# LayerNorm 3's sum from the pass that makes x1 and its squares from ScalarE's accumulator, with new order lists

### What does this kernel compute?

```python
h = layernorm(x) * (1 + ca) + sa                 # LayerNorm 1, x is [32, 512, 256]
q = elu(h Wq Wq2 + b) + 1;  k = elu(h Wk Wk2 + b) + 1;  v = h Wv Wv2 + b     # 16 heads of 16
o = (v @ (k^T q)) / (sum(q * k) + 1e-6)
y = h + o Wo + bo
x1 = x + ga * (gamma * (y - mean(y)) * rsqrt(var(y) + 1e-3) + beta)          # LayerNorm 2 inside
h2 = layernorm(x1) * (1 + cb) + sb               # LayerNorm 3: the one that is changed
g, u = fp4(h2) fp4(Wgate)^T, fp4(h2) fp4(Wup)^T  # fp4: blocks of 16 rounded to the E2M1 grid
out = x1 + gb * (fp4(silu(g) * u) fp4(Wdown)^T)
```

### Which lines change?

The pass that makes x1 also accumulates each row's sum. ScalarE makes minus the mean from it (`x1_sum`), squares x1 with that as bias while its accumulator adds up the squares (`x1_join`), and makes variance plus epsilon from the result. `bn_stats` and `bn_aggr` over x1 are gone. All five order lists are new; of them the beginning of TensorE's and of ScalarE's is shown, the rest differs in the same manner.

```diff
     "scalar": """
-        set_c w_size:0:0 stats_join:0:0 norm:0:0 norm:0:1 norm:0:2 set_qk norm:0:3 w_size:0:1 turn_h:0:0 w_size:0:2
-        set_rows project_qk:0:0 project_qk:0:1 split_rows project_qk:0:2 set_v project_qk:0:3 w_size:0:3 w_turn:0:0
...
+        set_c w_size:0:0 stats_join:0:0 norm:0:0 norm:0:1 norm:0:2 norm:0:3 set_qk w_size:0:1 turn_h:0:0 set_rows
+        w_size:0:2 project_qk:0:0 project_qk:0:1 project_qk:0:2 project_qk:0:3 w_size:0:3 split_rows w_turn:0:0 set_v
...
     "tensor": """
-        set_c set_qk turn_h:0:0 set_qk_row set_rows project_qk:0:0 project_qk:0:1 project_qk:0:2 set_v project_qk:0:3
-        set_bv states:0:0 w_turn:0:0 fold_v:0:0 w_turn:0:1 turn_r:0:0 attend:0:0 attend:0:1 project_o:0:0 project_o:0:1
-        project_o:0:2 project_o:0:3 turn_h:1:0 w_turn:0:2 hold:0:0 w_turn:0:3 project_qk:1:0 project_qk:1:1
-        project_qk:1:2 project_qk:1:3 hold:0:1 w_turn:0:4 states:1:0 w_turn:0:5 fold_v:1:0 turn_tail:-:0.0 turn_r:1:0
...
+        set_c set_qk turn_h:0:0 hold:0:0 set_qk_row set_rows set_v project_qk:0:0 project_qk:0:1 set_bv project_qk:0:2
+        project_qk:0:3 w_turn:0:0 states:0:0 hold:0:1 fold_v:0:0 turn_r:0:0 attend:0:0 attend:0:1 w_turn:0:1 w_turn:0:2
+        project_o:0:0 project_o:0:1 w_turn:0:3 project_o:0:2 project_o:0:3 turn_h:1:0 w_turn:0:4 project_qk:1:0
+        project_qk:1:1 project_qk:1:2 project_qk:1:3 w_turn:0:5 states:1:0 turn_tail:-:0.0 fold_v:1:0 gate_up:0:0.0
...
@@ -224,8 +224,9 @@
         ve2, rstd2 = (sb(n, [P, T]) for n in ("ve2", "rstd2"))
         s_f = sb("s_f", [P, KC, P])
         xb = sb("xb", [P, T, D])
-        stat3 = sb("stat3", [P, T, 6])
-        mv3 = sb("mv3", [P, T, 2])
+        sum3 = sb("sum3", [P, T])
+        dev3 = sb("dev3", [P, T])
+        unused3 = sb("unused3", [P, 2, D])
         ve3, nm3, rstd3, nmr3 = (sb(n, [P, T]) for n in ("ve3", "nm3", "rstd3", "nmr3"))
 
 
@@ -336,8 +337,8 @@
             xb_ready hT_mm hT_hi_ready hT_lo_ready qk_mm e_ready f_ready prod_ready qks_ready qks_e_ready
             qks_r_ready r_sp_ready s_mm s_ready rT_mm rT_ready wvs_mm bvs_mm wvs_hi_ready wvs_lo_ready bvs_ready
             o_mm o_ready y_mm bn2_ready mv2_ready ve2_ready rstd2_ready
-            u_ready x1_ready kept kept_late bn3_ready
-            mv3_ready ve3_ready nm3_ready rstd3_ready nmr3_ready norm3_ready h2m_ready h2_ready xq_m_ready
+            u_ready x1_ready kept kept_late dev3_ready
+            ve3_ready nm3_ready rstd3_ready nmr3_ready norm3_ready h2m_ready h2_ready xq_m_ready
             xq_ds_ready xq_r_ready xq_v_ready xq_a_ready xq_t_ready xq_g_ready xq_ready tail_mm tail_hi_ready
             tail_lo_ready gate_mm up_mm sg_ready hh_ready hq_m_ready hq_ds_ready hq_r_ready hq_v_ready
             hq_a_ready hq_t_ready hq_g_ready hq_ready hqT_mm hqT_ready tail_h_ready dn_mm f_o_ready out_ready
@@ -695,8 +696,26 @@
                 act.activation(ve2[:, cols], mv2[:, cols, 1], ACT.Identity,
                                bias=eps_ln[:, 1:2]).then_inc(S["ve2_ready"], 1)
 
+            def x1_sum(b, pair):
+
+                cols = slice(2 * pair, 2 * pair + 2)
+                reached(act, "x1_ready", b, T, 2 * pair + 1)
+                reached(act, "nmr3_ready", b, 2, pair, 2)
+                act.activation(nm3[:, cols], sum3[:, cols], ACT.Copy, scale=-1.0 / D).then_inc(S["nm3_ready"], 1)
+
             def x1_join(b, pair):
-                moments(b, 3, mv3, ve3, nm3, eps_ln[:, 0:1], 2, pair)
+
+                cols = slice(2 * pair, 2 * pair + 2)
+                reached(act, "nm3_ready", b, 2, pair)
+                reached(act, "ve3_ready", b, 2, pair, 2)
+                for t in (2 * pair, 2 * pair + 1):
+                    reached(act, "dev3_ready", b, T, t, 2)
+                    act.activation(unused3[:, t % 2], x1[:, t], ACT.Square, bias=nm3[:, t:t + 1],
+                                   accum_out=dev3[:, t:t + 1]).then_inc(S["dev3_ready"], 1)
+                reached(act, "dev3_ready", b, T, 2 * pair + 1)
+                reached(act, "rstd3_ready", b, 2, pair, 2)
+                act.activation(ve3[:, cols], dev3[:, cols], ACT.Identity, bias=eps_ln[:, 0:1],
+                               scale=1.0 / D).then_inc(S["ve3_ready"], 1)
 
             def set_c(*_):
 
@@ -869,7 +888,7 @@
                 spread_r=spread_r, turn_r=turn_r, fold_v=fold_v, keep=keep,
                 keep_late=keep_late, modulate=modulate, x_size=x_size, turn_tail=turn_tail,
                 gate_up=gate_up, h_size=h_size, turn_hidden=turn_hidden, stats_join=stats_join, y_join=y_join,
-                x1_join=x1_join))
+                x1_sum=x1_sum, x1_join=x1_join))
 
         @block.vector
         def _(dve):
@@ -1107,22 +1126,12 @@
                 reached(dve, "rstd2_ready", b, 2, pair)
                 reached(dve, "norm3_ready", b, T, tiles[1], T)
                 reached(dve, "kept", b, 1, 0, 1)
+                reached(dve, "nm3_ready", b, 2, pair, 2)
                 for t in tiles:
                     reached(dve, "u_ready", b, T, t)
                     reached(dve, "xb_ready", b, T, t)
                     dve.scalar_tensor_tensor(x1[:, t], y_u[:, t], rstd2[:, t:t + 1], xb[:, t], ALU.mult,
-                                             ALU.add).then_inc(S["x1_ready"], 1)
-
-            def x1_stats(b, pair):
-
-                tiles = (2 * pair, 2 * pair + 1)
-                reached(dve, "mv3_ready", b, T, tiles[1], T)
-                for t in tiles:
-                    reached(dve, "x1_ready", b, T, t)
-                    dve.bn_stats(stat3[:, t], x1[:, t]).then_inc(S["bn3_ready"], 1)
-
-            def x1_means(b, pair):
-                means(b, 3, stat3, mv3, 2, pair)
+                                             ALU.add, accum_out=sum3[:, t:t + 1]).then_inc(S["x1_ready"], 1)
 
             def x_max(b, t):
 
@@ -1234,11 +1243,11 @@
                 set_v=set_v, set_bv=set_bv, split_rows=split_rows, w_scale=w_scale, w_step=w_step, w_grid=w_grid,
                 w_turn=w_turn, stats=stats, turn_h=turn_h, project_qk=project_qk,
                 sum_heads=sum_heads, invert_qk=invert_qk, states=states, fold_v=fold_v, fold_v_low=fold_v_low,
-                attend=attend, y_gain=y_gain, y_add=y_add, y_stats=y_stats, x1_stats=x1_stats,
+                attend=attend, y_gain=y_gain, y_add=y_add, y_stats=y_stats, 
                 x_max=x_max, x_scale=x_scale, x_invert=x_invert, x_step=x_step, x_grid=x_grid,
                 turn_tail=turn_tail, gate_up=gate_up, h_max=h_max, h_scale=h_scale, h_invert=h_invert, h_step=h_step,
                 h_grid=h_grid, residual=residual,
-                set_sa=set_sa, stats_means=stats_means, y_means=y_means, x1_means=x1_means, w_max=w_max,
+                set_sa=set_sa, stats_means=stats_means, y_means=y_means, w_max=w_max,
                 w_invert=w_invert, guard_qk=guard_qk, split_qk_row=split_qk_row, split_qk_row_low=split_qk_row_low))
 
         @block.tensor
```

More of the change, by code:

```diff
@@ L37 @@
     "sync": """
-        store_rows spread:0:0 shift:0:3 spread:1:0 spread_gb shift:1:3 spread:2:0 shift:2:3 residual:0:1 spread:3:0
-        residual:0:3 residual:1:1 residual:1:3 residual:2:3 residual:2:1 residual:3:2 residual:3:1 residual:3:3""",
+        store_rows spread:0:0 shift:0:3 spread:1:0 spread_gb shift:1:3 spread:2:0 shift:2:3 spread:3:0 residual:0:1
+        residual:0:3 residual:1:3 residual:1:1 residual:2:3 residual:2:1 residual:3:2 residual:3:1 residual:3:3""",
     "gpsimd": """
-        w_fit:0:0 stats:0:0 w_fit:0:1 w_fill:0:0 w_fit:0:2 w_fill:0:1 set_rows project_qk:0:0 project_qk:0:1 w_fit:0:3
@@ L42 @@
[L42 to L56, removed]
@@ L57 @@
-        h_fit:3:3.1 h_fill:3:3.0 h_fill:3:3.1 residual:3:1 residual:3:2 residual:3:3""",
-    "scalar": """
-        set_c w_size:0:0 stats_join:0:0 norm:0:0 norm:0:1 norm:0:2 set_qk norm:0:3 w_size:0:1 turn_h:0:0 w_size:0:2
-        set_rows project_qk:0:0 project_qk:0:1 split_rows project_qk:0:2 set_v project_qk:0:3 w_size:0:3 w_turn:0:0
[L61 to L83, removed]
@@ L126 @@
-    "tensor": """
-        set_c set_qk turn_h:0:0 set_qk_row set_rows project_qk:0:0 project_qk:0:1 project_qk:0:2 set_v project_qk:0:3
-        set_bv states:0:0 w_turn:0:0 fold_v:0:0 w_turn:0:1 turn_r:0:0 attend:0:0 attend:0:1 project_o:0:0 project_o:0:1
-        project_o:0:2 project_o:0:3 turn_h:1:0 w_turn:0:2 hold:0:0 w_turn:0:3 project_qk:1:0 project_qk:1:1
-        project_qk:1:2 project_qk:1:3 hold:0:1 w_turn:0:4 states:1:0 w_turn:0:5 fold_v:1:0 turn_tail:-:0.0 turn_r:1:0
-        attend:1:0 gate_up:0:0.0 attend:1:1 gate_up:0:0.1 turn_tail:-:0.1 project_o:1:0 project_o:1:1 project_o:1:2
-        project_o:1:3 turn_h:2:0 gate_up:0:1.0 turn_hidden:0:0 gate_up:0:1.1 project_qk:2:0 project_qk:2:1
-        turn_tail:0.0:0.2 project_qk:2:2 down:0:0.1 project_qk:2:3 gate_up:0:2.0 down:0:0.0 turn_hidden:0:1 states:2:0
-        turn_tail:0.1:0.3 gate_up:0:2.1 fold_v:2:0 down:0:1.1 gate_up:0:3.0 attend:2:0 turn_r:2:0 gate_up:0:3.1
```

(98 more changed lines are left out.)

59 lines of the change are left out of this document (18 added, 41 removed).

### What does the profiler show before the change?

The page is one execution under the profiler, slowest core; times in us unless marked ns, Lnnn a source line. Parts: engine busy times, 40 slices in busy tenths (PEclk is TensorE's granted clock), DMA queues, the critical chain, the costliest instruction groups (busy, mean ns, idle before and its releaser), DMA issues. The chain is left out here.

```text
span 252.9 us, 4495 instructions; the slowest of 8 cores (250.3 to 252.9 us)
## 1 busy us (share of the span) xinstructions
PE 238.4 (94%) x1410; PEld 208.9 (83%) x1410; DVE 201.7 (80%) x438; ACT 125.6 (50%) x253; POOL 168.8 (67%) x197
## 2 busy tenths in 40 slices
...
DMA packets 4599, 12.98 MB, mean 51 GB/s; under 512 B 728, under 2 KB 1496, under 8 KB 4320
## 3 DMA queue, kind: packets, MB, share of 16 engines
...
## 5 line engine op out<-in xcount | busy, mean ns | idle before, releaser
L1249 PE MATMUL bank<-wgu_hi,tailT_hi 128*128 128x352 f32 x128 | 44.0, 344 | 0.9 <-ACT tailT_hi L842 0.9
L1249 PE MATMUL bank<-wgu_lo,tailT_hi 128*128 128x352 f32 x128 | 41.2, 322 | 0.0
L1249 PE MATMUL bank<-wgu_hi,tailT_lo 128*128 128x352 f32 x128 | 41.2, 322 | 0.0
L657 POOL TENSOR_TENSOR hq<-hq_t,hq_ds 128x704 f32<-128x704 f32 (+1 forms) x17 | 22.8, 1340 | 24.7 <-DVE hq_t L1220 24.6
L1524 PE MATMUL bank<-wdn,hqT 128*128 128x256 f32 x128 | 30.2, 379 | 0.0
L648 POOL TENSOR_TENSOR hq_v<-hh,hq_r 128x704 f32<-128x704 f32 (+1 forms) x17 | 23.0, 1356 | 10.6 <-DVE hq_r L1206 10.6
L1524 PEld LDWEIGHTS bank<-wdn,hqT 128*128 128x128 f32 x128 | 23.9, 190 | 2.9
L1249 PEld LDWEIGHTS bank<-wgu_hi,tailT_hi 128*128 128x128 f32 x128 | 24.0, 188 | 2.1 <-ACT tailT_hi L842 1.1
L850 ACT ACTIVATE sg<-bank 128x352 f32<-128x352 f32 x32 | 14.8, 461 | 20.4 <-PE bank L1249 20.2
L1249 PEld LDWEIGHTS bank<-wgu_lo,tailT_hi 128*128 128x128 f32 x128 | 24.1, 188 | 0.5
L1249 PEld LDWEIGHTS bank<-wgu_hi,tailT_lo 128*128 128x128 f32 x128 | 24.1, 188 | 0.0
...
## 6 DMA issues: line engine op xcount, KB each, us to landing
...
```

Of the source, the lines that this page charges most:

```text
L657: pool.tensor_tensor(blocks(hq[:, t % 2, c]), blocks(hq_g[:, c]), spread(hq_ds[:, t % 2, g]), ALU.mult).then_inc(S["hq_ready"], 1)
L1249: last = pe.matmul(out_, a, w, start=n == 0, stop=n == len(pairs) - 1)
```

### How long did it take before?

| | before |
|---|---|
| median of 3 runs | 254.31 us (253.77 to 254.86) |
| the profiled execution | 254.67 us, span of its slowest core 252.9 us |
| TensorE matmul | 238.4 us busy, 94% |
| TensorE weight load | 208.9 us, 83% |
| VectorE | 201.7 us, 80%, 438 instructions |
| GpSimd | 168.8 us, 67% |
| ScalarE | 125.6 us, 50%, 253 instructions |
| spans of the cores | 250.3 to 252.9 us, mean granted clock 0.986 to 0.993 |

### What did the forecast say?

TensorE, busy in 94% of the span, was taken as the bound. 1.6 us for the early stretch, 0.7 us for other waits ahead of 82 us and 0.2 us later gave 2.5 us off: 251.8 us, between 249.0 and 255.0.

### What happened to the run time?

New time over old: 1.008, so slower.

| | before | after |
|---|---|---|
| median | 254.09 us (253.77 to 254.86, 6 runs) | 256.54 us (255.64 to 262.64, 6 runs) |
| ratio | | 1.008, 95% interval 1.0046 to 1.0113 |
| the profiled execution | 254.67 us | 256.05 us, span of its slowest core 254.3 us |
| VectorE busy | 201.7 us | 200.9 us |
| ScalarE busy | 125.6 us | 133.1 us |

The kernel became slower by 0.8% where a gain of 1% was forecast.

What follows compares the result with a forecast made beforehand.

Steps and rivals of the forecast that it cites:

- against 50% busy: ScalarE, LayerNorm 3: gains 16 squaring passes of about 0.60 us, 9.6 us, while busy half the time.
- on TensorE's path in the dense stretch: TensorE, almost never idle between 82 and 246 us: the new statistics work does not delay it; worth 0 to 0.5 us.
- The chain to x2n stays about as long.: LayerNorm 3, per pair of tiles: 0.74 + 0.25 + 0.30 us go, 0.2 + 1.2 + 0.3 us come.
- VectorE loses 9.0 us and gets back some 1 us: VectorE, x1: 16 passes and 16 aggregations go, 9.0 us; the added sum may give back some 1 us.
- If the clock then holds, up to 3.4 us come back: TensorE, about 21.3 to 28.1 us: earlier xn tiles and filler may avoid 1.2 GHz; 1.6 us taken.
- other waits ahead of 82 us: TensorE before its dense stretch: the new lists shorten further waits, 0.7 us off.
- what VectorE's chain to the projections keeps: Early stretch: an unsized deduction from the up to 3.4 us, for VectorE's work ahead of the projections.
- The wait for xn that was to go: TensorE, early: a 1.6 us wait because ScalarE makes wqk_hi before the last xn tile; new lists make xn first.
- The way to the other side: Strongest slower case: ScalarE's queue delays copies TensorE needs, and the clock falls again: 256.7 us; slower by over 0.5%: 0.15.
- eight pairs at 0.3 us: In the slower case, squares waiting for nm3 hold up TensorE's copy by about 0.3 us in eight pairs.

Runs made afterwards that it cites:

- moments alone: Kernel before with its old order lists, but LayerNorm 3's statistics by x1's sum and ScalarE's squares: 254.1 us mean span, 3.1 us above the kernel before.
- lists alone: Changed kernel with its new order lists, but LayerNorm 3 back on bn_stats and bn_aggr: 256.0 us mean span, 5.0 us above the kernel before.

### Why the forecast of a gain was wrong

The forecast was 251.8 us, a gain of 2.5 us; the kernel took 256.54 us against 254.09.

**The main cause.** The squares of LayerNorm 3 on ScalarE hold its in-order list at places where TensorE needs what comes behind them. With the squares cut to 8 of 256 columns and nothing else touched, the mean span of a core fell from 253.1 to 251.3 us, the level of the kernel before (250.9 to 251.3 us). So without the length of the squares the loss is gone, within the 0.5 us or so by which the runs compare. The missing gain is not, since the kernel then only draws level; for that see the clock below. With the old order lists and the new moments alone a core took 3.1 us more than before, and TensorE had three waits more or longer, for the rounded input of the feed-forward part (xq, 1.3 us instead of 0.4), the low half of the folded value weights (wvs_lo, 0.9 us) and the gate after silu (sg, 0.9 us), each right behind a block of 1.65 us in which ScalarE makes the sum step, two squares and the variance, where it had made two steps of 0.4 us together. With those lists, squares of 8 columns brought two of the waits to 0.3 and 0.2 us, and the excess from 3.1 to 1.3 us.

**Squares "against 50% busy", none of it "on TensorE's path in the dense stretch", worth 0 to 0.5 us off.** This step failed. The forecast priced the squares rightly in sum, 9.6 us against 8.0 us of passes and 3.0 us of accumulator reads that overlap in part (ScalarE's busy time rose by 7.5 us), and then called them free by ScalarE's mean share. ScalarE was at 50% because it waits for other engines much of the time, not because it had slots of 1.2 us wherever the list says so. TensorE waits for the one step behind the block, not for the mean. In place of 0 to 0.5 us off, the new moments alone took 3.1 us more.

**"The chain to x2n stays about as long."** x2n is LayerNorm 3's result. The forecast had 1.29 us going and 1.7 us coming, and called this even. On ScalarE it is 0.4 us against 1.65 us, and the difference falls on every later step of the engine, not only on LayerNorm 3. The statistics that left VectorE gave nothing back at the one place looked at: with the old lists and the statistics gone, batch 1's projections start at 62.7 us (mean of four cores) instead of 62.9 us, and those cores had been 0.3 us ahead already at batch 0's last output projection.

**VectorE loses 9.0 us and gets back some 1 us.** The rows gave 5.8 us of passes and 16 aggregations at 157 ns, 2.5 us, together 8.3 us, where the forecast wrote 9.0 us by multiplying the mean of passes that overlap. VectorE's busy time fell by only 0.8 us: the pass with a sum averages 700 ns instead of 528 and has an accumulator read of 79 ns behind it, 4.1 us together, and other VectorE steps also took longer in their new places. The longer average is not the sum's own price but goes with the new lists: with the old lists the pass took 478 to 528 ns without the sum and 480 to 529 ns with it, over the profiled cores, and with the new lists 650 to 689 ns without the sum.

**"If the clock then holds, up to 3.4 us come back", 1.6 us taken for it and 0.7 us for other waits ahead of 82 us.** The first half came true: all 8 cores had been at 1.2 GHz for 3.4 or 6.8 us from about 21 us on, and none is now, and just behind that stretch the changed kernel is 1.6 us ahead (25.7 us against 27.3 us). The second half, that this time stays won, failed. At batch 1's first projection, the changed kernel has turned one more piece of the weights (0.6 us) but is 0.7 us behind (63.6 us against 62.9 us). On six of the 8 cores the fall had lasted 3.4 us, so that at most 1.7 us could come back there. The forecast had set against it only "what VectorE's chain to the projections keeps", without a number. From the start of batch 0's last output projection to batch 1's first projection it is 3.9 us before and 4.3 us now (4.0 us with squares of 8 columns), in which VectorE and ScalarE make what the projection reads. In this time the kernel before gave TensorE two pieces of weights to turn and 1.28 us of filler, and TensorE waited 0.45 us; the new lists have one piece and no filler there, so TensorE waits 2.5 us for hT_lo, the low half of batch 1's transposed h, and 5 of the 8 profiled cores go to 1.2 GHz for 3.4 us behind it. Filler of 2 us in that place took away both the fall and 0.9 us. The wait for xn that was to go did not: 1.8 us on the slowest core, where it had been 1.6 us. The forecast counted the waits that the lists removed and did not look for those they opened; the position of the filler in the new list was in the diff.

**The way to the other side** was named, "squares that wait for nm3 while TensorE needs a copy, and the clock falls a second time: 256.7 us". This is nearly what came (256.54 us), and it had the right engine and the second fall of the clock, but the closeness of the number is luck. All slower outcomes together were given 0.15. Instead of eight pairs at 0.3 us it was three pairs at 0.9 us in the old lists, and the squares' own length was enough. There is also a wait ahead of them: in the new lists ScalarE stands idle for 3.1 us in all for x1 ahead of the sum step (0.9 us in the old lists). It is there with squares of 8 columns too, where the kernel is level with the one before, and what it costs by itself was not measured.

**Between the parts.** Each part alone costs more than both together: moments alone 3.1 us, lists alone 5.0 us, both about 2 us, by the mean span of a core. The new lists do win back about 1 us of what the moments lose, but only for the new moments. Whether filler in the gap and short squares together would add up was not tried. How the 5.0 us of the lists alone split between the lists and the statistics steps, which had to be put somewhere in them, stays open.
